# Decay rows and C's factors broadcast by DMA in place of selector matmuls, with the causal mask on GpSimd

## The edit

The running sums rS go out to a DRAM buffer (step sst) and come back with a DMA whose source has a stride of zero over the 128 partitions (step sbc, four per block, 512 KB each, two buffers that are laid over the z staging tile and the convolution's accumulators). exp(s) goes the same way into ct (step esb, 512 KB per block in two DMAs). The steps es leave TensorE and ScalarE, E leaves TensorE, ScalarE's exponent now reads SBUF, and GpSimd zeroes the part above the diagonal with an affine_select. The split into bf16 parts goes, and the 16 selector products of step ct read f32. The diff, cut to its core (`acc` also becomes one tile of twice the width, and waits of the same kind are added where the buffers are shared):

```diff
-    out += [("c2", m), ("b", m, 1)] + gate[1]
+    out += [("c2", m), ("b", m, 1), ("sst", m)] + gate[1]
...
-    out += [("c3", m), ("b", m, 2), ("es", m, 0), ("es", m, 1)] + sq[0:2] + gate[2]
+    out += [("c3", m), ("b", m, 2), ("esb", m)] + ([("sbc", m, 0), ("sbc", m, 1)] if nxt else []) + sq[0:2] + gate[2]
...
-    out += [("b", m, 3), ("es", m, 2), ("es", m, 3)] + sq[2:4] + [("ct", m)] + gate[3]
+    out += [("b", m, 3)] + sq[2:4] + [("ct", m)] + gate[3]
+    if not nxt:
+        out += [("sbc", m, 0), ("sbc", m, 1)]
...
         out.append(("E", m, k // 2, k % 2))
+        if k in (1, 3):
+            out.append(("sbc", m, k // 2 + 2))
...
@@ -338,6 +339,8 @@
     sp_xc = nc.dram_tensor("sp_xc", [NM, INNER, CH], BF16, kind="Internal").ap()
     sp_z = nc.dram_tensor("sp_z", [NM, 128, KI * CH], BF16, kind="Internal").ap()
     sp_y = nc.dram_tensor("sp_y", [NM, 128, KI * CH], BF16, kind="Internal").ap()
+    sp_s = nc.dram_tensor("sp_s", [NM, NSUB * HEADS * SUB], F32, kind="Internal").ap()
+    sp_e = nc.dram_tensor("sp_e", [NM, HEADS * CH], BF16, kind="Internal").ap()
     sp_wbc = nc.dram_tensor("sp_wbc", [8 * 128, INNER], BF16, kind="Internal").ap()
 
     ctx = contextlib.ExitStack()
...
+        def sbuf(su):
+
+            return (zst[:].bitcast(F32), accb[:])[su % 2]
...
@@ -507,6 +510,48 @@
                     e.dma_start(out=sp_wbc[w_ * 128:(w_ + 1) * 128, :],
                                 in_=wr[:, w_ % NRING * INNER:(w_ % NRING + 1) * INNER]
                                 ).then_inc(sem[f"wst{w_ % NRING}"], 16)
+                elif kind == "sst":
+                    m = s[1]
+                    e.wait_ge(sem["ss"], NSUB * (m + 1))
+                    e.dma_start(
+                        out=bass.AP(sp_s.tensor, m * NSUB * HEADS * SUB,
+                                    [[SUB, HEADS], [HEADS * SUB, NSUB], [1, SUB]]),
+                        in_=rS[0:HEADS, :].rearrange("p (a b) -> p a b", a=NSUB)
+                    ).then_inc(sem["s_st"], 16)
+                    e.wait_ge(sem["es"], m + 1)
+                    e.dma_start(out=sp_e[m].rearrange("(a b) -> a b", a=HEADS),
+                                in_=es[0:HEADS, :]).then_inc(sem["e_st"], 16)
+                elif kind == "esb":
+                    m = s[1]
+                    e.wait_ge(sem["e_st"], 16 * (m + 1))
+                    if m > 0:
+
+                        e.wait_ge(sem["pc"], NSMALL[("Y", m - 1, 3, 3)] + 1)
+                    for hf in range(2):
+                        e.dma_start(
+                            out=ct[hf * 64:(hf + 1) * 64, :].rearrange(
+                                "p (a b) -> p a b", a=4),
+                            in_=bass.AP(sp_e.tensor, m * HEADS * CH + hf * CH,
+                                        [[0, 64], [2 * CH, 4], [1, CH]])
+                        ).then_inc(sem["esv"], 16)
+                elif kind == "sbc":
+                    _, m, su = s
+                    r = NSUB * m + su
+                    if su == 0:
+                        e.wait_ge(sem["s_st"], 16 * (m + 1))
+                        for k in range(2):
+                            e.wait_ge(sem[f"z_st{k}"], 16 * 4 * (m + 1))
+                    elif su == 1:
+                        e.wait_ge(sem["xc"], KI * (m + 1))
+                        if m == NM - 1:
+                            e.wait_ge(sem["gy"], GATED)
+                    else:
+                        e.wait_ge(sem["ex"], HEADS * (r - 1))
+                    e.dma_start(
+                        out=sbuf(su),
+                        in_=bass.AP(sp_s.tensor, r * HEADS * SUB,
+                                    [[0, 128], [1, HEADS * SUB]])
+                    ).then_inc(sem[f"sbl{su % 2}"], 16)
...
@@ -643,6 +687,14 @@
                     e.wait_ge(sem["xh"], n + 1)
                     e.tensor_copy(out=halo[:, ot * 3:ot * 3 + 3],
                                   in_=xp[:, lo + 512:lo + 515]).then_inc(sem["hs"], 1)
+                elif kind == "E":
+                    _, m, su, hb = s
+                    e.wait_ge(sem["ex"], HEADS * (NSUB * m + su) + 4 * hb + 4)
+                    lo = su * 1024 + hb * 512
+                    sl = eb[:, lo:lo + 512].rearrange("p (a b) -> p a b", a=4)
+                    e.affine_select(out=sl, in_=sl, compare_op=ALU.is_ge, fill=0.0,
+                                    base=0, channel_multiplier=-1,
+                                    pattern=[[0, 4], [1, SUB]]).then_inc(sem["eb"], 1)
...
@@ -820,7 +873,7 @@
                 elif kind == "ct":
                     m = s[1]
                     e.wait_ge(sem["nxe"], m + 1)
-                    e.wait_ge(sem["s3"], m + 1)
+                    e.wait_ge(sem["ss"], NSUB * (m + 1))
                     pb = smallbank(s)
                     for su in range(NSUB):
                         e.matmul(pb[:, su * 40:(su + 1) * 40], rN[:, su * SUB:(su + 1) * SUB],
@@ -828,26 +881,8 @@
                     for g in range(4):
                         mm = e.matmul(pb[:, 160 + g * 4:164 + g * 4],
                                       selg[:, g * 128:(g + 1) * 128],
-                                      bass.AP(s3, SUB - 1, [[CH, RW], [SUB, NSUB]]),
+                                      bass.AP(rS, SUB - 1, [[CH, RW], [SUB, NSUB]]),
                                       start=True, stop=True)
-                    mm.then_inc(sem["pc"], 1)
-                elif kind == "es":
-                    _, m, i = s
-                    e.wait_ge(sem["es"], m + 1)
-                    e.matmul(smallbank(s)[:], selg[:, i * 128:(i + 1) * 128], es[:],
-                             start=True, stop=True).then_inc(sem["pc"], 1)
-                elif kind == "E":
-                    _, m, su, hb = s
-                    e.wait_ge(sem["s3"], m + 1)
-                    pb = smallbank(s)
-                    e.matmul(pb[:], ident[:], bass.AP(kb, KB_AT["negr"][0], [[KB, 128], [0, 4], [1, 128]]),
-                             start=True, stop=False)
-                    for hq in range(4):
-                        h = hb * 4 + hq
-                        mm = e.matmul(pb[:, hq * 128:(hq + 1) * 128],
-                                      one_head(h),
-                                      s3[:, su * SUB:(su + 1) * SUB],
-                                      start=False, stop=(hq == 3))
                     mm.then_inc(sem["pc"], 1)
...
@@ -1042,25 +1079,25 @@
                                  ).then_inc(sem["colT"], 1)
                     e.activation(out=lamc[:], in_=pb[:, 160:176], func=AF.Exp
                                  ).then_inc(sem["lam"], 1)
-                elif kind == "es":
-                    _, m, i = s
-                    e.wait_ge(sem["pc"], NSMALL[s] + 1)
-                    e.activation(out=ct[:, i * CH:(i + 1) * CH], in_=smallbank(s)[:],
-                                 func=AF.Copy).then_inc(sem["esv"], 1)
                 elif kind == "E":
                     _, m, su, hb = s
-                    e.wait_ge(sem["pc"], NSMALL[s] + 1)
-                    e.wait_ge(sem["colT"], m + 1)
+                    r = NSUB * m + su
+                    if hb == 0:
+                        e.wait_ge(sem[f"sbl{su % 2}"], 16 * (r // 2 + 1))
+                    if su == 0 and hb == 0:
+                        e.wait_ge(sem["colT"], m + 1)
+                        if m > 0:
+                            e.wait_ge(sem["mg"], 2 * NSUB * m)
                     for hq in range(4):
                         h = hb * 4 + hq
                         e.activation(out=eb[:, su * 1024 + h * 128:su * 1024 + (h + 1) * 128],
-                                     in_=smallbank(s)[:, hq * 128:(hq + 1) * 128], func=AF.Exp,
+                                     in_=sbuf(su)[:, h * 128:(h + 1) * 128], func=AF.Exp,
                                      bias=colT[:, su * 40 + h:su * 40 + h + 1]
-                                     ).then_inc(sem["eb"], 1)
+                                     ).then_inc(sem["ex"], 1)
...
@@ -1225,11 +1264,12 @@
                     if m > 0:
                         e.wait_ge(sem["pc"], NSMALL[("ct", m - 1)] + 1)
                         e.wait_ge(sem["es"], m)
+                        e.wait_ge(sem["s_st"], 16 * m)
                     e.tensor_scalar(out=rN[:], in0=rB[:], scalar1=acol[:], scalar2=None,
                                     op0=ALU.mult).then_inc(sem["dta"], 1)
...
@@ -1246,22 +1286,10 @@
                         in0=rN[32:40, :].rearrange("p (a b) -> p a b", a=NSUB),
                         in1=bass.AP(rS, 32 * CH + SUB - 1, [[CH, 8], [SUB, NSUB], [0, SUB]]),
                         op=ALU.add).then_inc(sem["nx1"], 1)
-
-                    if m > 0:
-                        e.wait_ge(sem["pc"], NSMALL[("E", m - 1, 3, 1)] + 1)
-                    e.tensor_copy(out=s3[:], in_=rS[:]).then_inc(sem["s3a"], 1)
-                    e.wait_ge(sem["s3a"], 2 * m + 1)
```

(67 more changed lines are left out.)

## The program it belongs to

```python
x = x + 0.5 * ffn(layernorm(x))          # ffn: einsum with sign(weight), 1024 -> 1024
x = x + attn(layernorm(x))               # below
x = x + 0.5 * ffn(layernorm(x))
# attn, x is 16 x 4096 x 1024, INNER 2048, 8 heads of 256, STATE 64
z = u @ Wz.T
x = silu(causal_conv(u @ Wx.T))          # 4 taps over the sequence
b = (x @ Wb.T); c = (x @ Wc.T)           # 8 heads x 64 each
dt = softplus(x @ Wdt.T + b_dt)          # 8 numbers per position
a = -exp(log_a)
# scan over positions, for each head:
#   state = exp(dt_t * a) * state + (dt_t * b_t) x_t ;  y_t = c_t . state
y = y + d_param * x
yn = (y - mean) / sqrt(var + eps)        # per sequence and head, over all positions
out = (yn * silu(z)) @ Wout.T
```

## The kernel as it stood

| | before |
|---|---|
| median of 3 runs | 2835.52 us (2827.72 to 2840.82) |
| the profiled execution, its own time | 2841.11 us |
| its span | 2839.5 us |
| PE busy | 2664.6 us (94%) |
| VectorE (DVE) busy | 1991.7 us (70%) |
| ScalarE (ACT) busy | 1396.0 us (49%) |
| GpSimd (POOL) busy | 463.9 us (16%) |
| moved by DMA | 421.26 MB, mean 148 GB/s |
| mean granted TensorE clock of that core | 0.970 |
| share of PE in the chain that ended last | 79% |

### One profiled run, no edit

One profiled execution on the slowest core, in us unless ns is written; L12 is line 12 of the kernel. 1 busy time (PEld: TensorE's weight loads), 2 busy tenths in 40 slices (PEclk: granted clock), 3 DMA queues, 4 the chain that ended last, 5 costly groups with the idle time before them and its releaser, 6 DMA issues.

```text
span 2839.5 us, 51460 instructions; the slowest of 8 cores (2794.4 to 2839.5 us)
## 1 busy us (share of the span) xinstructions
PE 2664.6 (94%) x14856; PEld 1328.9 (47%) x14856; DVE 1991.7 (70%) x3475; ACT 1396.0 (49%) x2640; POOL 463.9 (16%) x976
## 2 busy tenths in 40 slices
PE   5799999999999999999999999999687999999998
PEld 2355454554545455454545454554344444444443
DVE  5467778677777877766777778687456766766674
ACT  4465656465565646554555656465353323323330
POOL 2112222221221212121212112131111000000000
PEclk9899999999999999988999999999788999999999
DMA  8755545646554564635365445646964666567643
GB/s 150 163 141 142 128 133 128 159 118 143 145 125 124 136 161 120 140 103 121 113 144 145 127 122 137 157 111 141 171 168 149 186 207 230 178 189 228 203 137 111
DMA packets 430081, 421.26 MB, mean 148 GB/s; under 512 B 327920, under 2 KB 360944, under 8 KB 420080
## 3 DMA queue, kind: packets, MB, share of 16 engines
q1 hardware_dynamic: 395680, 251.99, 33.5%
q0 software_dynamic: 34128, 165.98, 22.7%
HBM read 218.98 MB, written 155.19 MB: 132 GB/s over the span
## 4 chain that ended last, share of the span: by engine, by line
PE 79%; DVE 8%; issue 5%; DMA 4%; ACT 3%; SPq 1%; DVEq 0%; POOL 0%; ACTq 0%; POOLq 0%
PE pb L751 24%; PE pb L807 15%; PE pb L793 15%; PE pb L776 13%; DVE acc L1203 3%; PE pb L887 2%; PE pb L762 2%; PE pb L891 2%; DMA sp_z<-zst 2%; PE pb L905 1%; DMA uF<-ut 1%; ACT acc L988 1%; PE pb L847 1%; DVE mg L1296 1%; PE pb L843 1%
## 5 line engine op out<-in xcount | busy, mean ns | idle before, releaser
L1203 DVE SCALAR_TENSOR_TENSOR acc<-xp,kfc,acc 128x512 f32<-128x512 bf16 x768 | 569.3, 751 | 172.3 <-ACT acc L988 111.6
L751 PE MATMUL pb<-uF,wz 128*128 128x512 bf16 x2048 | 494.1, 385 | 18.5 <-ACT zst L1008 18.5
L751 PE MATMUL pb<-uF,wx 128*128 128x512 bf16 x2048 | 484.6, 386 | 10.3 <-ACT acc L988 4.9
L776 PE MATMUL pb<-xc,wr 128*128 128x512 bf16 x2048 | 460.7, 385 | 2.1 <-DMA wr<-sp_wbc 2.1
L751 PEld LDWEIGHTS pb<-uF,wx 128*128 128x128 bf16 x2048 | 201.8, 99 | 265.3 <-issue 49.9
L751 PEld LDWEIGHTS pb<-uF,wz 128*128 128x128 bf16 x2048 | 199.6, 99 | 253.9 <-issue 49.7
L776 PEld LDWEIGHTS pb<-xc,wr 128*128 128x128 bf16 x2048 | 201.2, 99 | 246.1 <-issue 28.1
L793 PE MATMUL pb<-wf,xtm 128*128 128x512 bf16 x1024 | 243.9, 382 | 0.0
L807 PE MATMUL pb<-wz,wx 128*128 128x512 bf16 x1024 | 228.3, 385 | 7.0 <-DVE wx L1386 7.0
L793 PE MATMUL pb<-wf,uF 128*128 128x512 bf16 x1024 | 225.6, 381 | 6.7 <-DMA uF<-ut 5.2
L807 PE MATMUL pb<-wz,xc 128*128 128x512 bf16 x1024 | 224.8, 382 | 5.6 <-DVE xc L1386 5.6
(11 more groups left out here) (146 smaller groups left out, 3267.7 us busy)
## 6 DMA issues: line engine op xcount, KB each, us to landing
wr<-sp_wbc POOLq DMA_DIRECT2D x120, 512.0 KB, 4.9
sp_xc<-xc SPq DMA_DIRECT2D x64, 512.0 KB, 3.3
sp_z<-zst SPq DMA_DIRECT2D x128, 256.0 KB, 2.1
sp_y<-xc SPq DMA_DIRECT2D x64, 512.0 KB, 5.4
sp_x<-xb SPq DMA_DIRECT2D x16, 1024.0 KB, 4.6
wx<-sp_y POOLq DMA_DIRECT2D x8, 2048.0 KB, 10.4
wx<-sp_z POOLq DMA_DIRECT2D x8, 2048.0 KB, 9.6
xc<-sp_y POOLq DMA_DIRECT2D x8, 2048.0 KB, 10.3
```

Of the source, the lines that this page charges most:

```text
L751: mm = e.matmul(pb[:], w_[:, lo:lo + 128], uF[:, k * CH:(k + 1) * CH], start=(k == 0), stop=(k == KD - 1))
L776: mm = e.matmul(pb[:], wr[:, lo + k * 128:lo + (k + 1) * 128], xc[m % 2][:, k * CH:(k + 1) * CH], start=(k == 0), stop=(k == KI - 1))
L1203: e.scalar_tensor_tensor(out=acc[ot % 2][:], in0=xp[:, lo + k:lo + k + CH], scalar=cw[:, ot * 4 + k:ot * 4 + k + 1], in1=acc[ot % 2][:], o ...
```

## Measured

New time over old: 1.0305, so slower.

The kernel takes 2928.97 us (median of 4 runs, 2909.68 to 2968.39) against 2831.62 us before (4 runs); the ratio is 1.0305, 95% interval 1.0246 to 1.0365. The change makes it 3% slower.

The account below looks back on a forecast made before the run. The prediction took TensorE to bound the kernel where the change acts: 2835.5 - 70 (selector work) + 6 (f32 products) + 8 (last block) + 5 (collisions) = 2784 us, range 2758 to 2832 us.

Parts of the forecast that it names:

- The work that leaves TensorE: Selector work on TensorE's chain: 128 E steps and 32 es pairs removed, 84 us, taken as 70 us at the mean clock.
- The selector products of ct in f32: Added on TensorE: 64 selector products in f32, 0.12 us each against 0.02 us in bf16, about 6 us more.
- The last block: At the kernel's end nothing covers the broadcast loads, about 8 us more.
- the two landings that the prediction had in mind: In the last block, two broadcast loads landing in a row ahead of ScalarE's work, about 8 us.
- the buffers are requested two to three f groups before their exponents, just enough, in a stretch where DMA idles: Broadcasts of sub-blocks 2 and 3, f stretch: a 4.9 us landing fits within two to three groups of 2.6 us.
- among the b projections: Where the first two decay broadcasts and ct's would be requested, with DMA already at 0.76.
- some 5 us: Allowance in the whole kernel for collisions of the broadcasts with weight loads and transposes.
- GpSimd's masks fall where it does nothing: GpSimd's masks land in its idle time and are needed only at the scan; no time was added for them.
- The rival that the prediction named: Broadcasts hold up weight loads, transposes and z stores over 5 us in each of 16 blocks, near 2850 us; slower: 0.08.

## Review

### Why the prediction was wrong

The prediction was 2784 us (2758 to 2832), a gain of 50; the kernel went from 2831.62 to 2928.97 us, 97 slower, at a ratio of 1.0305. In what follows a block's f stage is its eight f groups, and its c stage runs from there to the first x matmul of the next block; uF is the input of that x stage, made by a layernorm and DMA transposes. Times in a c stage count from its start, as means of blocks 2 to 14 on the slowest core of each kernel or, where said, on another.

**The main cause of the measured outcome** is the order of work behind late exponents. The 15 c stages grew from 216.5 to 347.0 us, while the f stages shrank by 49.5, because the broadcasts make ScalarE's exponents end 6.6 us into the c stage in place of 1.5, and the next layernorm on ScalarE and a weight load on GpSimd are queued behind them.

**The work that leaves TensorE was priced nearly right.** The prediction took 70 us off for the selector matmuls at the mean clock; by its figures 52 of them fall into the 15 f stages. These stages, where TensorE is the limit, lost 49.5 us; most went from 17.3 or 17.4 to 13.8 us. The selector products of ct in f32 were priced at 6 us, 7 too low: a product is recorded as two matmuls, and the prediction took the price of one. The four products of a block take 0.90 us where the bf16 ones took 0.09, 13 us in all. The last block was priced at 8 us more; the end of the kernel from the last dt on grew by 6.3. That is the right size, but it was not traced to the two landings that the prediction had in mind.

**The step that failed is "the buffers are requested two to three f groups before their exponents, just enough, in a stretch where DMA idles".** It is about the last two of a block's four decay broadcasts. It took a landing of 4.9 us, which came out (4.3 and 4.7 us), and f groups of 2.6 us, which did not: a group takes 1.7 us once the selector matmuls are gone. Above all it gave no time to the first two. They were asked for only about as the f stage began, and not among the b projections, took 7.7 and 8.3 us beside a weight load and the broadcast of exp(s), and landed more than half-way through an f stage of 13.8 us. The last two use the same buffers and had to wait for the exponents of the first two. So the exponents ended 6.6 us after the start of the c stage, 1.5 before.

By itself that delays nothing, since the first product with the decays starts at 71.6 us or later. But the prediction asked whether the exponents would get their data and stopped there. ScalarE works through its list in order, and behind the exponents stood the reciprocal deviations of the next layernorm: the second was computed at 8.5 us in place of 2.6, the last transpose of uF issued at 12.7 in place of 5.7 and landed at 23.1 in place of 13.2, and the next x stage, which had started at 14.4, started at 23.4. Nine microseconds in each block are the 130 us that the c stages grew by. The prediction put "some 5 us" in the whole kernel on such collisions.

**"GpSimd's masks fall where it does nothing" failed as well.** GpSimd did compute nothing there, but it issues the weight load of the last c projection, and in order: 7.4 us after the start of c in place of 4.2. TensorE waited 70.2 us for that load in all (2.1 before), and in one block, after a wait of 3.55 us, its next 16 matmuls took 6.37 us in place of 3.5, at a granted clock of 0.56.

**How the cause was shown.** It was shown by moving work and nothing else, in two steps. With the layernorm steps put ahead of the exponents of the last two sub-blocks, all DMA kept, the ratio fell from 1.0305 to 1.0101 (1.001 to 1.0191), and the 15 c stages from 338 to 279 us (medians of the cores; 214 before). With the weight load also ahead of the last two masks, all DMA and all masks kept, the c stages took 242 to 259 us on four cores and the next x stage started at 16.5 us; the time of that kernel stays open, as one run alone could be compared (2855.78 us). With the masks and the bias of the exponents taken out in its place, again with all DMA kept, the ratio was 0.9995, the time of the kernel before. Order can also hurt. With all eight masks behind the load and the layernorm steps ahead, the same work had a ratio of 1.0485: the masks in a row held a layernorm instruction of VectorE of 0.55 us for 5.2 us.

**The rival that the prediction named**, broadcasts that hold up weight loads and transposes by over 5 us a block, had the right symptom and was part of the 0.08 given to a slower kernel. As the direct cause it does not fit: the late load and the last two transposes stand behind the exponents of the last broadcast, so no decay broadcast was in flight when they were issued. Traffic has a part all the same. With 4 MB of small broadcasts added to the change and the exponents as late as in it, the ratio was 1.0459 in place of 1.0305. Issued from the same queue to DRAM on top of the kernel before, 42 MB in slower DMAs gave 1.0509, and with the decay broadcasts cut from 512 to 64 KB, orders unchanged, the ratio was 1.0167; but the second of these also makes the exponents earlier, and the first is another load than the change's. What the change's bytes cost with their landing time held fixed was not isolated. In the kernel without masks x starts at 16.9 us (core 6), 2.5 later than before, so some 37 us in 15 blocks are still lost there. The last transpose is issued 2.4 us later than before and takes 1.1 us longer to land; which share of this is traffic is not shown.

### What to carry to other kernels

When a value comes later than before, ask what else stands behind its consumer in that engine's order, and also behind its consumer's consumer: here TensorE never waited for the decays, and the kernel lost 3% through a layernorm and a weight load that were queued after them. A stage that gets shorter also takes cover away from every transfer under it, so slack has to be counted again in the new stage lengths. Work that is moved to an idle engine is free only if that engine issues no DMA behind it that someone waits for. On GpSimd it must also not run in one long row where VectorE has an instruction that it holds up, here a tensor_scalar from SBUF to SBUF.

### What the runs showed of the hardware

- A VectorE tensor_scalar of 128x1024 bf16 from SBUF to SBUF, 0.55 us otherwise, took 5.2 us when it started beside eight GpSimd masks (128x512 bf16, 0.63 us each) in a row. Where each mask waited for its exponents it took 0.61 us at most in the changed kernel, and 0.98 with the layernorm steps ahead. batch_norm_stats of VectorE beside the row of masks took 0.70 us at most, 0.68 otherwise.
- A DMA that repeats one 4 KB row over 128 partitions of SBUF landed in 6.0 us (median), no slower than a plain load of 512 KB in the same kernel (6.7). The last two of a block, with little beside them, took 4.3 and 4.7 us, and the first two 7.7 and 8.3, with a weight load and each other beside them. With DRAM as its target, on top of the kernel before, it took 14.9.
- The last DMA transpose of a block (128x1024 bf16, SBUF to SBUF) landed 7.6 us after its issue when issued at 5.7 us in the c stage, 10.4 when issued at 12.7, 13.7 when issued at 10.4 with all masks behind the load and the layernorm steps ahead, and 7.6 again when issued at 16.1 with the masks alone moved. On two cores of one program, an issue 1.4 us later became a landing 4.3 us later.
- After 3.55 us of idle time TensorE did 16 matmuls in 6.37 us, against 3.5 without. The granted clock in that stretch was 0.56, near the lower of its two levels (1.2 and 2.4 GHz), and 1.00 in the 48 matmuls before the idle time.
